# Gated cross-attention on one Trainium2 core: attention of a batch one step later, behind the next batch's transposes, and the x logits of a tile one step ahead of its logits from a

## The chip, the core and the metric

The kernel runs on one core of a Trainium2 chip. The metric is device time in microseconds (us). Three runs of the kernel before took 161.47, 161.52 and 161.88 us; the median is 161.52.

## What is computed

Per batch (16 of them, 112 query rows, 375 memory rows):

```python
memory_proj = einsum('bme,de->bmd', memory, W_mem)            # 375 x 512 from 375 x 256
scores = einsum('bnd,bmd->bnm', x, memory_proj) / sqrt(512)
attn = softmax(scores)
memory_context = einsum('bnm,bmd->bnd', attn, memory_proj)
gate = sigmoid(concat([x, memory_context]) @ W_gate.T + b_gate)
fused = x + gate * memory_context
out = fused * rsqrt(mean(fused**2) + 1e-6) * norm_w
```

## The kernel before

The projection of the memory is folded away. Queries are projected to the 256 memory features (q = x W_mem), the attention yields a, 256 features per row, and the context is a W_mem^T. The part of the gate's logits that comes from the context is a times ww, a product of weights made once at the start.

Most products are made of three f32r matmuls each, of a high and a low part of both operands (high x high, high x low, low x high). ACT makes the high part (a copy that rounds), DVE or POOL the low part (a subtraction), each a semaphore on. Only the transposes of the probabilities and the attention are plain f32 matmuls.

The order of the work is written out by hand for each engine, in a loop over steps b = 1 to 15, and semaphores tie the engines. What PE does in a step, by the functions of the code:

- score(b+1): six matmuls 128x376 into p_scores. ACT may make exp only after DVE's row maximum.
- transpose_probs(b): three transposes of batch b's normalised probabilities into p_probsT; DVE copies them to SBUF (read_probsT).
- logits_from_x(t, (0, 1)): half of the x part of tile t's gate logits, six matmuls 128x512 into bank p_logit[t % 2]. A tile is 128 of the 1792 rows; tile_after(b) gives tile b - 1 for b up to 7, none for b = 8, and tile b - 2 after that.
- in steps 2, 6 and 8 queries(g, 0): the first half of the queries of the next four batches (group g), 12 matmuls 128x448 into p_q.
- attend(b): the attention of batch b into p_aT, 12 matmul records 128x112. ACT and DVE make high and low part of a from it (high_a, low_a).
- logits_from_x(t, (2, 3)): the second half of the x logits.
- in steps 2, 6 and 8 queries(g, 1): the second half of the queries, into a spare logit bank (SPARE_LOGIT).
- logits_from_a(t): six matmuls more into the tile's logit bank; they need aT_ready, that is low_a of the tile's last batch. context(t): six matmuls into p_ctx.

Behind PE, per tile: add_bias (DVE), tanh (ACT), gate_context (DVE), fuse (POOL), square (ACT), root (POOL, two small operations), output (DVE) and a store (SP). DVE's step before is gate_context, neg_row_max, read_probsT, normalise, low_memory, low_a, output, add_bias. low_memory(b+2) waits for ACT's high_memory(b+2), which stands in ACT's queue behind exp and square. POOL also makes the low parts of x of groups 1 to 3 (low_x), the ones that queries(g, 0) waits for, part by part. SP issues loads and stores in order; a load of a memory (load_memN) waits for an older attention.

Of the kernel before, what the change touches and what calls it, by code (L numbers as in the profile page):

```python
# [12 lines left out]
B, N, M, D, E = 16, 112, 375, 512, 256  # L13
R = B * N
GROUP = 4
G = B // GROUP
# [6 lines left out]
XN = 4  # L23
# [6 lines left out]
SPARE_LOGIT = {1: 0, 2: 0, 3: 1}  # L30

HIGH_X_AT = {2: [(2, 0)], 3: [(2, 1)], 5: [(3, 0)], 6: [(3, 1)]}
# [17 lines left out]
def build(nc: bass.Bass, xT, xN, memT, memN, w_mem, w_memT, w_gateT, vecs, out):  # L50
    with ExitStack() as ctx:
# [94 lines left out]
        def _(sp):  # L146
# [50 lines left out]
            for b in range(1, B):  # L197
                before = tile_before(b)
# [8 lines left out]
                if before is not None:  # L207
                    store(before)
                    if before + XN < T:
                        load_rows(before + XN)  # L210
# [5 lines left out]
        def _(pe):  # L216
# [32 lines left out]
            def queries(g, e):  # L249
                if e == 0:  # L250
                    into = p_q
                    pe.wait_ge(q_ready, KE * g)
                else:
                    into = p_logit[SPARE_LOGIT[g]]
                    pe.wait_ge(biased, {1: 1, 2: 5, 3: 6}[g])
                for k in range(KD):
                    if e == 0:
                        pe.wait_ge(xs_lo_ok, KD * (g - 1) + k + 1)
                    mm = q_part(g, e, k, into)
                mm.then_inc(q_made, 1)  # L260
# [51 lines left out]
            def logits_from_x(t, ks):  # L312
                rows = slice(P * t, P * (t + 1))
                if ks[0] == 0:
                    g = (P * (t + 1) - 1) // NG
                    if g:
                        pe.wait_ge(xs_lo_ok, KD * g)
                    if t >= 2:
                        pe.wait_ge(biased, t - 1)
                    if t == 7:  # L320
                        pe.wait_ge(q_ready, KE * G)
                for k in ks:
                    pe.wait_ge(wg_lo_ok, k + 1)
                    three(p_logit[t % 2][:, :], x_hi[:, k, rows], x_lo[:, k, rows], wg_hi[:, k], wg_lo[:, k],
                          k == 0, False)
# [34 lines left out]
            attend(0)  # L360

            for b in range(1, B):
                t = tile_after(b)
                if b + 1 < B:
                    score(b + 1)
                transpose_probs(b)
                if t is not None:
                    logits_from_x(t, (0, 1))
                if b in QUERIES_OF:
                    queries(QUERIES_OF[b], 0)  # L370
                attend(b)
                if t is not None:
                    logits_from_x(t, (2, 3))
                if b in QUERIES_OF:
                    queries(QUERIES_OF[b], 1)
                if t is not None:
                    logits_from_a(t)
                    context(t)

        @block.scalar  # L380
        def _(act):
# [79 lines left out]
            high_a(0)  # L461
# [3 lines left out]
            for b in range(1, B):  # L465
                t, before = tile_after(b), tile_before(b)
                if b + 1 < B:
                    exponentials(b + 1)
                if b == 1:
                    high_a(1)  # L470
                    high_x(1, 0)
                    high_x(1, 1)
                if before is not None:
                    square(before)
                if b + 2 < B:
                    high_memory(b + 2)
                if b in QUERIES_OF:
                    high_q(QUERIES_OF[b], 0, p_q)
                if b > 1:
                    high_a(b)  # L480
                if b in QUERIES_OF:
                    high_q(QUERIES_OF[b], 1, p_logit[SPARE_LOGIT[QUERIES_OF[b]]])
                for g, half in HIGH_X_AT.get(b, ()):
                    high_x(g, half)
                if t is not None:
                    tanh(t)
# [3 lines left out]
        def _(dve):  # L490
# [94 lines left out]
            for b in range(1, B):  # L585
                t, before = tile_after(b), tile_before(b)
                if before is not None:
                    gate_context(before)
                if b + 1 < B:
                    neg_row_max(b + 1)  # L590
                if b > 1:
                    read_probsT(b)
                if b == 1:
                    for e in range(KE):
                        low_ww(e)
                    low_a(1)
# [4 lines left out]
                if b + 1 < B:  # L601
                    normalise(b + 1)
                if b + 2 < B:
                    low_memory(b + 2)
                if b in QUERIES_OF:
                    low_q(QUERIES_OF[b], 0, p_q)
                if b > 1:
                    low_a(b)
                if b in QUERIES_OF:
                    low_q(QUERIES_OF[b], 1, p_logit[SPARE_LOGIT[QUERIES_OF[b]]])  # L610
                if before is not None:
                    output(before)
                if t is not None:
                    add_bias(t)
            gate_context(T - 1)
            output(T - 1)

        @block.gpsimd
        def _(pool):
# [26 lines left out]
            for b in range(1, B):  # L646
                before = tile_before(b)
                if before is not None:
                    fuse(before)
                    root(before)  # L650
                for g, k in LOW_X_AT.get(b, ()):
                    low_x(g, k)
# [36 lines left out]
```

## Time and profile before

| | us |
|---|---|
| median of the runs | 161.52 |
| the profiled execution, its own time | 162.57 |
| its span | 160.8 |
| PE busy | 151.9 |
| weight loads (PEld) busy | 131.8 |
| DVE busy | 92.2 |
| ACT busy | 66.2 |
| POOL busy | 47.9 |

The rows of a timeline give start and duration in us. Matmuls are pipelined: the recorded duration of one (0.39 us for 128x512) overlaps with the next, so the pace is read from start to start. "x12" are twelve instructions in one row. A wait in front of an instruction is printed in brackets with what ended it; a wait of PE that is shorter than the recorded overlap shows only as a later start.

### The profile page before, as it was taken

To read this page: it belongs to the slowest core of one execution; us is meant where nothing else is said; L and a number is where in the kernel's file an instruction comes from. 1 tells how busy PE (TensorE), PEld (TensorE's weight loads), DVE (VectorE), ACT (ScalarE), POOL (GpSimd) and SP (SyncE) were. 2 spreads that over 40 slices of the span, in tenths; PEclk is the share of its full clock that TensorE was granted. 3 is DMA by queue.
4 is the path that set the end of the run, shared out by engine and by line. 5 is a ranking of instruction groups with operands and counts; after the bars stand their busy time and mean duration, and the time that the engine had idled before them with its cause. 6 is when DMAs were issued, how large, how long until landed. Compare 5 with 4: busy or idle time off the path is not lost.

```text
span 160.8 us, 2270 instructions
## 1 busy us (share of the span) xinstructions
PE 151.9 (95%) x808; PEld 131.8 (82%) x808; DVE 92.2 (57%) x168; ACT 66.2 (41%) x139; POOL 47.9 (30%) x61
## 2 busy tenths in 40 slices
PE   7999999999999999999999999999999999999910
PEld 7888988898888888899897997898988887888800
DVE  0878899761775756154466638365565655624411
ACT  3767777352362515361561523251515152322130
POOL 1000005940662753074057500050404031313140
PEclk9999999999999999999999999999999999999995
DMA  5999999910272639461163521851817121010101
GB/s 153 372 399 411 414 402 394 412 68 0 71 260 95 230 82 372 168 217 42 50 205 136 181 80 65 253 200 65 256 72 259 65 67 52 19 47 18 65 0 65
DMA packets 11098, 27.27 MB, mean 170 GB/s; under 512 B 1232, under 2 KB 2256, under 8 KB 11088
## 3 DMA queue, kind: packets, MB, share of 16 engines
q1 hardware_dynamic: 10800, 26.68, 45.9%
q10 hardware_dynamic: 288, 0.46, 0.8%
q8 instruction: 6, 0.10, 0.3%
q14 instruction: 4, 0.03, 0.1%
HBM read 23.46 MB, written 3.67 MB: 169 GB/s over the span
## 4 chain that ended last, share of the span: by engine, by line
PE 95%; DVE 1%; POOL 1%; issue 0%; ACT 0%; POOLq 0%; ACTq 0%; DVEq 0%
PE p_logit L218 14%; PE p_logit L220 14%; PE p_logit L219 14%; PE p_aT L307 13%; PE p_ctx L219 4%; PE p_ctx L218 4%; PE p_ctx L220 4%; PE p_scores L283 4%; PE p_scores L285 3%; PE p_scores L290 3%; PE p_probsT L297 3%; PE p_scores L348 2%; PE p_q L218 2%; PE p_q L219 2%; PE p_q L220 2%; PE p_ctx L265 1%
## 5 line engine op out<-in xcount | busy, mean ns | idle before, releaser
L636 POOL TENSOR_TENSOR wg<-wg 128x512 f32<-128x512 f32 x14 | 18.0, 1288 | 59.6 <-DVE wg L547 59.4
L630 POOL TENSOR_TENSOR x_lo<-x_raw,x_hi 128x448 fp32r<-128x448 f32 x12 | 18.9, 1591 | 36.0 <-ACT x_hi L383 36.0
L307 PEld LDWEIGHTS p_aT<-wq,mem_n 128*128 128x128 f32 x192 | 23.8, 191 | 1.2 <-issue 0.2
L218 PE MATMUL p_logit<-wg_hi,x_hi 128*128 128x512 f32 x56 | 24.4, 435 | 0.2 <-issue 0.2
L307 PE MATMUL p_aT<-wq,mem_n 128*128 128x112 f32 x192 | 23.8, 274 | 0.0
L428 ACT ACTIVATE wg<-wg 128x512 f32<-128x512 f32 x14 | 8.8, 631 | 35.6 <-DVE wg L542 35.6
L220 PE MATMUL p_logit<-wg_lo,x_hi 128*128 128x512 f32 x56 | 22.1, 395 | 0.0
L219 PE MATMUL p_logit<-wg_hi,x_lo 128*128 128x512 f32 x56 | 21.8, 390 | 0.0
L493 DVE TENSOR_TENSOR mem_t_lo<-mem_t,mem_t_hi 128x752 fp32r<-128x752 f32 x16 | 15.0, 940 | 10.5 <-ACT mem_t_hi L383 10.4
L401 ACT ACTIVATE probs<-p_scores,neg_max 112x375 f32<-112x375 f32 x16 | 9.2, 575 | 23.2 <-DVE neg_max L519 23.2
L547 DVE SCALAR_TENSOR_TENSOR wg<-wg,p_ctx 128x512 f32<-128x512 f32 x14 | 9.6, 689 | 12.7 <-PE p_ctx L220 7.3
L542 DVE TENSOR_TENSOR wg<-p_logit,bw 128x512 f32<-128x512 f32 x14 | 9.7, 690 | 12.4 <-PE p_logit L220 12.4
L553 DVE SCALAR_TENSOR_TENSOR wg<-wg,rstd,bw 128x512 f32<-128x512 f32 x14 | 12.2, 872 | 3.2 <-POOL rstd L643 3.1
L383 ACT ACTIVATE mem_t_hi<-mem_t 128x752 fp32r<-128x752 f32 x16 | 13.1, 818 | 0.0
L220 PEld LDWEIGHTS p_logit<-wg_lo,x_hi 128*128 128x128 f32 x56 | 10.5, 187 | 2.5
L432 ACT ACTIVATE wg<-wg 128x512 f32<-128x512 f32 x14 | 8.8, 631 | 7.3 <-POOL wg L636 7.3
L218 PEld LDWEIGHTS p_logit<-wg_hi,x_hi 128*128 128x128 f32 x56 | 10.6, 189 | 1.5 <-issue 0.4
L219 PEld LDWEIGHTS p_logit<-wg_hi,x_lo 128*128 128x128 f32 x56 | 10.6, 190 | 1.3
L218 PE MATMUL p_logit<-ww_hi,aT_hi 128*128 128x512 f32 x28 | 11.3, 404 | 0.0
L219 PE MATMUL p_ctx<-wc_hi,aT_lo 128*128 128x512 f32 x28 | 11.1, 396 | 0.0
L218 PE MATMUL p_ctx<-wc_hi,aT_hi 128*128 128x512 f32 x28 | 11.0, 395 | 0.0
L219 PE MATMUL p_logit<-ww_hi,aT_lo 128*128 128x512 f32 x28 | 11.0, 394 | 0.0
(87 smaller groups left out, 284.8 us busy)
## 6 DMA issues: line engine op xcount, KB each, us to landing
mem_n<-memN SPq DMA_DIRECT2D x16, 384.0 KB, 6.3
mem_t<-memT SPq DMA_DIRECT2D x16, 376.0 KB, 4.0
wg<-xN SPq DMA_DIRECT2D x14, 256.0 KB, 2.7
out<-wg SPq DMA_DIRECT2D x14, 256.0 KB, 2.0
x_raw<-xT SPq DMA_DIRECT2D x3, 896.0 KB, 12.3
wg<-w_gateT SPq DMA_DIRECT2D x4, 512.0 KB, 7.4
wq<-w_mem SPq DMA_DIRECT2D x4, 128.0 KB, 3.9
wc<-w_memT SPq DMA_DIRECT2D x1, 512.0 KB, 10.6
```

Of the source, the lines that this page charges most:

```text
L218: pe.matmul(out, w_hi, m_hi, start=first, stop=False)
L219: pe.matmul(out, w_lo, m_hi, start=False, stop=False)
L220: return pe.matmul(out, w_hi, m_lo, start=False, stop=last)
L307: mm = pe.matmul(p_aT[:, e * N:(e + 1) * N], mem_n[:, b % GROUP, t * E + e * P:t * E + (e + 1) * P], probsT[:, b % 2, t * N:(t + 1) * N], ...
L383: nc.scalar.activation(out, whole, ACT.Copy, scale=scale).then_inc(done, 1)
L401: nc.scalar.activation(probs[0:N, b % 2, 0:M], p_scores[0:N, 0:M], ACT.Exp, bias=neg_max[0:N, b % GROUP:b % GROUP + 1], accum_out=row_sum[ ...
L493: nc.vector.tensor_tensor(out, whole, f32(high), ALU.subtract).then_inc(done, 1)
L542: nc.vector.tensor_tensor(gated[:, t % 2], p_logit[t % 2][:, :], bw[:, 0], ALU.add).then_inc(biased, 1)
L547: nc.vector.scalar_tensor_tensor(out=gated[:, t % 2], in0=gated[:, t % 2], scalar=1.0, in1=p_ctx[t % 2][:, :], op0=ALU.add, op1=ALU.mult)\
L553: nc.vector.scalar_tensor_tensor(out=x_nat[:, t % XN], in0=x_nat[:, t % XN], scalar=rstd[:, t:t + 1], in1=bw[:, 1], op0=ALU.mult, op1=ALU. ...
L630: nc.gpsimd.tensor_tensor(x_lo[:, k, cols], x_raw[:, g % 2, k], f32(x_hi[:, k, cols]), ALU.subtract).then_inc(xs_lo_ok, 1)
L636: nc.gpsimd.tensor_tensor(x_nat[:, t % XN], x_nat[:, t % XN], gated[:, t % 2], ALU.add).then_inc(fused, 1)
```

## The change

Attention of batch b - 1 runs in step b, right behind the transposes of batch b; the loop has a step more (b = 16). In step b the whole x part of tile_after(b) is made, and then logits_from_a and context of the tile before it (tile_before(b)). All that follows PE (gate, fuse, square, root, output, store) runs a step later (tile_gated). The queries use p_q alone, for both halves; the spare logit banks are gone. X logits are made with all products with the high part of wg first. DVE makes low_a ahead of low_memory, and some work of the start is put in another order on ACT and DVE. Last, the output of the last tile but one comes behind the fuse of the last one.

```diff
-SPARE_LOGIT = {1: 0, 2: 0, 3: 1}
-HIGH_X_AT = {2: [(2, 0)], 3: [(2, 1)], 5: [(3, 0)], 6: [(3, 1)]}
+HIGH_X_AT = {1: [(1, 0), (1, 1)], 2: [(2, 0)], 3: [(2, 1)], 5: [(3, 0)], 6: [(3, 1)]}
...
+def tile_gated(b):
+    return tile_before(b - 1) if b > 1 else None
...
             def queries(g, e):
-                if e == 0:
-                    into = p_q
-                    pe.wait_ge(q_ready, KE * g)
-                else:
-                    into = p_logit[SPARE_LOGIT[g]]
-                    pe.wait_ge(biased, {1: 1, 2: 5, 3: 6}[g])
+                pe.wait_ge(q_ready, KE * g + e)
...
             def transpose_probs(b):
                 pe.wait_ge(probs_ready, b + 1)
+                if b:
+                    pe.wait_ge(probsT_ready, b)
...
-                    if t == 7:
-                        pe.wait_ge(q_ready, KE * G)
...
             score(1)
-            attend(0)
-            for b in range(1, B):
-                t = tile_after(b)
+            logits_from_x(0, (0, 1))
+            for b in range(1, B + 1):
+                t, before = tile_after(b) if b < B else None, tile_before(b)
                 if b + 1 < B:
                     score(b + 1)
-                transpose_probs(b)
-                if t is not None:
-                    logits_from_x(t, (0, 1))
-                if b in QUERIES_OF:
-                    queries(QUERIES_OF[b], 0)
-                attend(b)
-                if t is not None:
-                    logits_from_x(t, (2, 3))
-                if b in QUERIES_OF:
+                if b < B:
+                    transpose_probs(b)
+                if b == 6:
+                    queries(2, 0)
+                attend(b - 1)
+                if b == 8:
+                    queries(3, 0)
+                if b == 1:
+                    logits_from_x(0, (2, 3))
+                    logits_from_x(1, (0, 1))
+                elif b == 2:
+                    logits_from_x(1, (2, 3))
+                elif b == B:
+                    logits_from_x(T - 1, (2, 3))
+                elif t == T - 1:
+                    logits_from_x(t, (0, 1))
+                elif t is not None:
+                    logits_from_x(t, (0, 1, 2, 3))
+                if b == 2:
+                    queries(1, 0)
+                if before is not None:
+                    logits_from_a(before)
+                if b in (2, 6):
                     queries(QUERIES_OF[b], 1)
-                if t is not None:
-                    logits_from_a(t)
-                    context(t)
+                if before is not None:
+                    context(before)
+                if b == 8:
+                    queries(3, 1)
...
@@ vector @@
+            low_wg(0)
             read_probsT(0)
-            low_wg(0)
             neg_row_max(1)
+            low_wg(1)
             low_memory(2)
             normalise(1)
-            low_wg(1)
-            low_wg(2)
-            low_a(0)
-            read_probsT(1)
-            low_wg(3)
...
             gate_context(T - 1)
+            dve.wait_ge(fused, T)
+            output(T - 2)
             output(T - 1)
```

On PE, step 4 before, from the last x logits of its first half to its first logits from a; the transposes (p_probsT) stand six rows ahead of it (p_aT is the attention, p_logit from x_hi and x_lo the x logits, p_logit from aT_hi the logits from a):

```order
L220 MATMUL p_logit<-wg_lo,x_hi 128x512
L307 MATMUL p_aT<-wq,mem_n 128x112 x6
L218 MATMUL p_logit<-wg_hi,x_hi 128x512
L219 MATMUL p_logit<-wg_hi,x_lo 128x512
L220 MATMUL p_logit<-wg_lo,x_hi 128x512
L218 MATMUL p_logit<-wg_hi,x_hi 128x512
L219 MATMUL p_logit<-wg_hi,x_lo 128x512
L220 MATMUL p_logit<-wg_lo,x_hi 128x512
L218 MATMUL p_logit<-ww_hi,aT_hi 128x512
```

and the same step of the change, from its transposes on:

```order
L298 MATMUL p_probsT<-ident,probs 128x112 x3
L308 MATMUL p_aT<-wq,mem_n 128x112 x6
L323 MATMUL p_logit<-wg_hi,x_hi 128x512
L324 MATMUL p_logit<-wg_hi,x_lo 128x512
L323 MATMUL p_logit<-wg_hi,x_hi 128x512
L324 MATMUL p_logit<-wg_hi,x_lo 128x512
L323 MATMUL p_logit<-wg_hi,x_hi 128x512
L324 MATMUL p_logit<-wg_hi,x_lo 128x512
L323 MATMUL p_logit<-wg_hi,x_hi 128x512
L324 MATMUL p_logit<-wg_hi,x_lo 128x512
L327 MATMUL p_logit<-wg_lo,x_hi 128x512 x4
L222 MATMUL p_logit<-ww_hi,aT_hi 128x512
```

The attention has moved up to the transposes, it is that of the batch before, and all twelve x logits stand between it and the logits from a.

On DVE, the same step before, from the row maximum of batch 5 on (mem_t_lo is the low part of a memory, aT_lo that of a):

```order
L519 TENSOR_REDUCE neg_max<-p_scores 112x1
L534 COPY wq<-p_probsT 128x336
L525 RECIPROCAL row_inv<-row_sum 112x1
L527 TENSOR_SCALAR probs<-probs,row_inv 112x375
L493 TENSOR_TENSOR mem_t_lo<-mem_t,mem_t_hi 128x752
L493 TENSOR_TENSOR aT_lo<-p_aT,aT_hi 128x2x112
L553 SCALAR_TENSOR_TENSOR wg<-wg,rstd,bw 128x512
```

and of the change:

```order
L531 TENSOR_REDUCE neg_max<-p_scores 112x1
L546 COPY wq<-p_probsT 128x336
L537 RECIPROCAL row_inv<-row_sum 112x1
L539 TENSOR_SCALAR probs<-probs,row_inv 112x375
L505 TENSOR_TENSOR aT_lo<-p_aT,aT_hi 128x2x112
L505 TENSOR_TENSOR mem_t_lo<-mem_t,mem_t_hi 128x752
L565 SCALAR_TENSOR_TENSOR wg<-wg,rstd,bw 128x512
```

The low part of a has moved ahead of the low part of the memory.

On DVE at the start, before, behind the copy of the first transposes (wg_lo are the four low parts of wg):

```order
L534 COPY wq<-p_probsT 128x336
L493 TENSOR_TENSOR wg_lo<-wg,wg_hi 128x512
L519 TENSOR_REDUCE neg_max<-p_scores 112x1
L493 TENSOR_TENSOR mem_t_lo<-mem_t,mem_t_hi 128x752
L525 RECIPROCAL row_inv<-row_sum 112x1
L527 TENSOR_SCALAR probs<-probs,row_inv 112x375
```

and of the change:

```order
L505 TENSOR_TENSOR wg_lo<-wg,wg_hi 128x512
L546 COPY wq<-p_probsT 128x336
L531 TENSOR_REDUCE neg_max<-p_scores 112x1
L505 TENSOR_TENSOR wg_lo<-wg,wg_hi 128x512
L505 TENSOR_TENSOR mem_t_lo<-mem_t,mem_t_hi 128x752
L537 RECIPROCAL row_inv<-row_sum 112x1
L539 TENSOR_SCALAR probs<-probs,row_inv 112x375
```

The second low part of wg now lies between the row maximum of batch 1 and the normalisation of batch 1.

## Rows read from the trace of the kernel before

**Rows 1.** The page, part 4: the chain that ended last, by engine.
```profile
PE 95%; DVE 1%; POOL 1%; issue 0%; ACT 0%; POOLq 0%; ACTq 0%; DVEq 0%
```
**Rows 2.** The chain of waits in step 3: start, duration, engine, tile and line.
```profile
42.91 0.29 PE p_probsT L297 x3
...
43.68 0.23 PE p_logit L220
...
44.60 1.32 PE p_aT L307 x12
```
**Rows 3.** Timeline of PE, step 3: start, duration, instruction; x logits to logits from a.
```profile
46.93 0.39 PE L220 MATMUL p_logit<-wg_lo,x_hi 128*128 128x512 f32 x1
47.31 0.47 PE L218 MATMUL p_logit<-ww_hi,aT_hi 128*128 128x512 f32 x1
47.62 0.39 PE L219 MATMUL p_logit<-ww_hi,aT_lo 128*128 128x512 f32 x1
```
**Rows 4.** Timeline of DVE, step 3: the two low parts before that join.
```profile
45.92 0.94 DVE L493 TENSOR_TENSOR mem_t_lo<-mem_t,mem_t_hi 128x752 fp32r<-128x752 f32 x1 [1.07 <-ACT mem_t_hi L383]
46.78 0.38 DVE L493 TENSOR_TENSOR aT_lo<-p_aT,aT_hi 128x224 fp32r<-128x224 f32 x1
```
**Rows 5.** Timeline of PE: transposes to x logits in step 3, and in step 9.
```profile
42.75 0.45 PE L297 MATMUL p_probsT<-ident,probs 112*128 112x112 f32 x3
...
43.29 0.40 PE L219 MATMUL p_logit<-wg_hi,x_lo 128*128 128x512 f32 x1
...
96.79 0.45 PE L297 MATMUL p_probsT<-ident,probs 112*128 112x112 f32 x3
...
97.72 0.39 PE L219 MATMUL p_logit<-wg_hi,x_lo 128*128 128x512 f32 x1
```
**Rows 6.** The page, part 5: weight loads of the attention; busy, mean ns, idle.
```profile
L307 PEld LDWEIGHTS p_aT<-wq,mem_n 128*128 128x128 f32 x192 | 23.8, 191 | 1.2 <-issue 0.2
```
**Rows 7.** Timeline of DVE at the start, in front of the second transposes.
```profile
18.38 0.68 DVE L493 TENSOR_TENSOR wg_lo<-wg,wg_hi 128x512 fp32r<-128x512 f32 x1
18.98 0.55 DVE L519 TENSOR_REDUCE neg_max<-p_scores 112x1 f32<-112x375 f32 x1
19.44 0.93 DVE L493 TENSOR_TENSOR mem_t_lo<-mem_t,mem_t_hi 128x752 fp32r<-128x752 f32 x1
20.29 0.15 DVE L525 RECIPROCAL row_inv<-row_sum 112x1 f32<-112x1 f32 x1
20.48 0.41 DVE L527 TENSOR_SCALAR probs<-probs,row_inv 112x375 f32<-112x375 f32 x1
```
**Rows 8.** Timeline of PE: transposes and attention of batch 1, last queries part, step 2.
```profile
21.42 0.45 PE L297 MATMUL p_probsT<-ident,probs 112*128 112x112 f32 x3
...
23.11 1.49 PE L307 MATMUL p_aT<-wq,mem_n 128*128 128x112 f32 x12
...
33.16 0.36 PE L218 MATMUL p_q<-x_hi,wq_hi 128*128 128x448 f32 x1
```
**Rows 9.** Timeline, step 2: first matmul behind the queries, and their low part.
```profile
38.92 0.40 PE L218 MATMUL p_logit<-ww_hi,aT_hi 128*128 128x512 f32 x1
...
39.70 0.62 DVE L513 SCALAR_TENSOR_TENSOR q_lo<-p_logit,q_hi 128x448 fp32r<-128x448 f32 x1 [3.30 <-ACT q_hi L383]
```
**Rows 10.** Timeline of ACT and POOL: high and low parts of x of group 1.
```profile
24.88 1.78 ACT L383 ACTIVATE x_hi<-x_raw 128x896 fp32r<-128x896 f32 x2
26.56 0.83 ACT L383 ACTIVATE mem_t_hi<-mem_t 128x752 fp32r<-128x752 f32 x1
...
25.98 5.88 POOL L630 TENSOR_TENSOR x_lo<-x_raw,x_hi 128x448 fp32r<-128x448 f32 x4 [24.51 <-ACT x_hi L383]
```
**Rows 11.** Instructions of tile x_raw: POOL's low parts, ns min/median/max, first and last start.
```profile
L630 POOL TENSOR_TENSOR x_lo<-x_raw,x_hi x12: 1154/1601/2120, 26.0 to 85.8; 128x448 fp32r<-128x448 f32 x12
```
**Rows 12.** Timeline of POOL and DVE behind the last matmul.
```profile
156.31 0.19 POOL L640 TENSOR_SCALAR mean<-sq_sum 128x1 f32<-128x1 f32 x1 [0.84 <-ACT wg L432]
...
157.17 0.75 DVE L553 SCALAR_TENSOR_TENSOR wg<-wg,rstd,bw 128x512 f32<-128x512 f32 x1 [3.10 <-POOL rstd L643]
```

More of the change, by code:

```diff
@@ L206, in _ @@
                     load_memN(b + 3)
[L207 to L210, printed above, removed]
+                if gated_last is not None:
+                    store(gated_last)
+                    if gated_last + XN < T:
+                        load_rows(gated_last + XN)
             store(T - 1)
@@ L258, in queries @@
                         pe.wait_ge(xs_lo_ok, KD * (g - 1) + k + 1)
-                    mm = q_part(g, e, k, into)
+                    mm = q_part(g, e, k, p_q)
                 mm.then_inc(q_made, 1)
@@ L319, in logits_from_x @@
                         pe.wait_ge(biased, t - 1)
-                    if t == 7:
-                        pe.wait_ge(q_ready, KE * G)
+                for k in ks:
+                    pe.wait_ge(wg_hi_ok, k + 1)
+                    pe.matmul(p_logit[t % 2][:, :], x_hi[:, k, rows], wg_hi[:, k], start=(k == 0), stop=False)
+                    pe.matmul(p_logit[t % 2][:, :], x_lo[:, k, rows], wg_hi[:, k], start=False, stop=False)
                 for k in ks:
                     pe.wait_ge(wg_lo_ok, k + 1)
-                    three(p_logit[t % 2][:, :], x_hi[:, k, rows], x_lo[:, k, rows], wg_hi[:, k], wg_lo[:, k],
-                          k == 0, False)
+                    pe.matmul(p_logit[t % 2][:, :], x_hi[:, k, rows], wg_lo[:, k], start=False, stop=False)
             def logits_from_a(t):
@@ L460, in _ @@
                 high(ww_hi[:, e], p_ww[e][:, :], ww_hi_ok)
-            high_a(0)
             act.wait_ge(ld_wc, 16)
             high(wc_hi[:, :, :], wc[:, :, :], wc_hi_ok, 0.5)
-            for b in range(1, B):
-                t, before = tile_after(b), tile_before(b)
+            for b in range(1, B + 1):
+                before, gated_last = tile_before(b), tile_gated(b)
                 if b + 1 < B:
                     exponentials(b + 1)
[L469 to L474, printed above, removed]
+                if b == 6:
+                    high_q(2, 0, p_q)
+                high_a(b - 1)
+                if gated_last is not None:
+                    square(gated_last)
                 if b + 2 < B:
                     high_memory(b + 2)
+                if b in (2, 8):
+                    high_q(QUERIES_OF[b], 0, p_q)
+                if before is not None:
+                    tanh(before)
                 if b in QUERIES_OF:
[L478 to L482, printed above, removed]
+                    high_q(QUERIES_OF[b], 1, p_q)
                 for g, half in HIGH_X_AT.get(b, ()):
                     high_x(g, half)
-                if t is not None:
-                    tanh(t)
             square(T - 1)
@@ L600, in _ @@
                         .then_inc(wc_lo_ok, 1)
-                if b + 1 < B:
-                    normalise(b + 1)
-                if b + 2 < B:
+                if 1 < b < B - 2:
                     low_memory(b + 2)
-                if b in QUERIES_OF:
[L606 to L614, printed above, removed]
+                if gated_last is not None and b < B:
+                    output(gated_last)
+                if b in (2, 8):
+                    low_q(QUERIES_OF[b], 0, p_q)
+                if before is not None:
+                    add_bias(before)
+                if b in QUERIES_OF:
+                    low_q(QUERIES_OF[b], 1, p_q)
             gate_context(T - 1)
+            dve.wait_ge(fused, T)
+            output(T - 2)
             output(T - 1)
@@ L644, in root @@
                     .then_inc(rstd_made, 1)
[L646 to L650, printed above, removed]
+            for b in range(1, B + 1):
+                gated_last = tile_gated(b)
+                if gated_last is not None:
+                    fuse(gated_last)
+                    root(gated_last)
                 for g, k in LOW_X_AT.get(b, ()):
```

25 lines of the change are left out of this document (17 added, 8 removed).

## The prediction

> **What bounds the kernel.** I read the page first: the chain that ended last is 95% PE [rows 1], and in the timeline of PE one matmul follows another almost everywhere. Neither kernel differs from the other in the number or the shapes of matmuls, so only three things can move the time: PE's waits, the joins between kinds of matmul, and what stands before PE's first and behind its last instruction. The start is the same up to the first transposes. So I looked in the timeline for places where PE starts later than its pace allows. The pace comes from the chain: 0.23 us for a 128x512 matmul, 0.29 for the three transposes of a batch, 1.32 for an attention [rows 2]. The profiled execution took 162.57 us with a span of 160.8, so 1.8 us lie around the span; it stands 1.05 above the median of 161.52, and I carry only the difference over to the median. A measurement of this kernel can tell 0.3%, 0.48 us, from no change.
>
> I write A(b) for the attention of batch b, T(b) for its transposes, X(t) for the x logits of tile t, La(t) and C(t) for its logits from a and its context, Q(g,e) for a half of the queries of group g.
>
> **Gain 1: the joins X to La.** In step 3 PE goes from X to La from 46.93 to 47.62 in two matmuls, 0.69 us where 0.46 is the pace [rows 3]: 0.15 to 0.22 of waiting, and the first matmul after a wait takes 0.31 instead of 0.23. Cause: only half of X (1.4 us) lies between A(b) and La, and on DVE the low part of a, which La needs, is queued behind the low part of a memory, which itself had waited 1.07 us for ACT [rows 4]. Its end (47.16) to PE's start (47.31) is 0.15, the price I use for DVE to PE. Steps 7 and 13 show the same join; three times 0.23 is **0.69 us**. After the change the whole of X(t) lies between A(b-1) and La, 12 matmuls or 2.8 us, and the low part of a stands ahead of that of the memory, so the cover doubles and the queue in front shrinks. I take the whole 0.69. Should it return, it is at most what it was.
>
> **Gain 2: X(7).** In step 9 PE needs 0.93 from the first transpose to the second matmul of X(7), against 0.54 where nothing is late [rows 5]. X(7) waits there for the last queries to leave its logit bank. They now go into p_q, so the wait has no cause left: **0.39 us**.
>
> **Gain 3: kinds of matmul.** The transposes and the attention are plain f32, the rest is f32r. In the undisturbed join 0.54 is 0.29 + 0.23 and 0.02 more [rows 2, 5]. T followed by A makes one such join less in each of 15 steps: at most 15 x 0.02 = 0.3. No row shows A right behind T. Attentions follow each other at 1.32/12 = 0.11, transposes at 0.29/3 = 0.097, so if a transpose before an attention takes the attention's pace, 0.013 is lost again, 0.007 a step remains: **0.1 us**. The other end is a loss: the weight load of an attention is recorded at 0.19 us [rows 6]; were all of it that a transpose does not cover exposed, 15 x (0.19 - 0.097) = 1.4 us would be lost. I take 0.1, because attentions at 0.11 hide that same load from each other.
>
> **Loss 1: the start.** DVE now makes the low part of wg 1 between the row maximum of batch 1 and the memory, and the normalised batch 1 that T(1) waits for comes later: maximum at 18.98, then 0.46 (to the next start), wg 0.60, memory 0.85, reciprocal 0.19, normalise 0.41 [rows 7], and 0.15 to PE: 21.64. T(1) stood at 21.42 [rows 8]. Loss **0.22 us**. PE's other waits there (for exp, for wg 1) lie inside this one, as six matmuls of X(0) (1.4) replace A(0) (1.3) in front of it. Bounds 0.1 to 0.5, by whether the 0.15 and one DVE start shift.
>
> **Loss 2: one bank for the queries.** Q(1,1) now waits until Q(1,0) has been read out of p_q by ACT and DVE. From the end of a queries' product to the end of its low part: 38.92 to 39.70 + 0.62 = 40.32, 1.40 us [rows 9]; with 0.15 to PE 1.55. Between them stands La(0), 6 x 0.23 = 1.39. The rest, 0.16, and the slow first matmul, 0.08, make **0.25 us**, between 0 and 0.5. In groups 2 and 3 an A, an X and a La, or a La and a C, lie between (2.8 us or more): nothing. The scores that need the second half come after C and two score matmuls, 1.39 + 0.34 = 1.73 against the 1.55: nothing, but only 0.2 to spare; if that goes, 0.1 a group.
>
> **Edits at nothing.** X in another order (all wg high parts first) has the same matmuls, and asks for wg low later. T's new wait (probs read from PSUM) is for work a whole step back. Gate, fuse, square, root and output of a tile run one step later on DVE, POOL and ACT: PE's C two tiles on has more than a step of cover. On SP a memN load waits for an attention that is one step later, with a store and a load of rows queued behind it; memN is read four steps on, the rows as late; without that cover A would wait for it. The x load of group 2, queued behind the first such memN, is first read at the end of step 2. The last two tiles: below.
>
> **Sum.** -0.69 - 0.39 - 0.10 + 0.22 + 0.25 = -0.71 us: 161.52 - 0.71 = **160.8**, and a span of about 160.1.
>
> **Rivals.** *POOL comes too late for Q(1,0).* Relative to T(1), A(0) and A(1) now stand before Q(1,0) where A(1), La(0) and C(0) stood: 12 x 0.23 - 1.32 = 1.44 earlier; less the 0.22, the last part of Q(1,0), at 33.16 before, is due at 31.94 [rows 8]. It needs the four low parts of x on POOL, 25.98 to 31.86 before [rows 10]. These start after ACT's high parts, which now come behind high_a(0) and a memory: A(0) starts at 21.64 + 0.29 = 21.93 where A(1) started at 23.11, 1.18 earlier, the memory takes 0.83 of it, so POOL starts 0.35 earlier, at 25.63, and with 5.88 and 0.15 is done at 31.66, 0.28 in time. It decides at 1.54 us an operation: these four took 1.47, the twelve have a median of 1.60 and a worst of 2.12 [rows 11]. At the median PE waits 0.24 + 0.08: **161.1**; at the worst 2.4: 163.2. For it: DVE's work beside these four changes. Against: it is no more of it. "SBUF — State Buffer" of the Trainium skill, section "SBUF: two separate sides", says that a DVE operation with two SBUF inputs and a POOL operation that reads SBUF block each other for the whole instruction. The trace agrees that POOL's same operation spreads from 1.15 to 2.12, which by that rule is DVE's doing, so the rule speaks against this change wherever DVE's and POOL's work comes to lie together anew. By the rows of these four operations the sum stays at -0.71; by the rule, with a blocked operation as slow as the worst, it is +1.7.
>
> *The attention's load is not hidden behind a transpose* (slower): place, each of 15 steps; price 0.093 each; time 160.8 + 0.1 + 1.4 = **162.3**. It undoes the gain from 0.05 us a step on. For it: the load is recorded at twice a transpose. Against: attentions follow at 0.11 with the same loads.
>
> *The tail.* The output of the last tile but one now runs on DVE between the last tile's fuse and its own output, beside POOL's root. Fuse ends at 155.47 (156.31 less 0.84), an output takes 0.75, so DVE is free at about 156.3, POOL's mean starts at 156.31 and the last output at 157.17 [rows 12]: it fits by a hair on POOL and by 0.9 on DVE. If POOL were held for the whole output, up to 0.75: 160.8 + 0.75 = **161.5**.
>
> *The waits come back elsewhere*: PE runs so close behind DVE and ACT that what it no longer waits for at La it waits for at the next transposes or scores. Then no more than the 0.7 is given back: **161.5**. Against: between the scores of a batch and its transposes lies as much PE work as before.
>
> **How the numbers follow.** Forecast 0.57. POOL 0.17 (0.12 of it up to the median's price or a little over, within 0.3%; 0.05 near the worst, slower). Load not hidden 0.08, slower. Tail 0.08 and waits elsewhere 0.10, both within 0.3%. Faster (below 161.04) 0.57, same 0.30, slower (above 162.00) 0.13. The forecast's own range is from all bounds on the good side (-0.69 - 0.39 - 0.3 + 0.1 + 0: 160.2) to 161.0. The range of 8 in 10 starts at 160.2, goes up over the rivals within 0.3% to 161.9 and leaves out the slower ones.
>
> **What would show it.** Right: the joins X to La at the pace of 0.46 for two matmuls; no late X(7); T(1) near 21.6; Q(1,1) some 0.2 late; T to A with no gap beyond 0.11. Wrong: Q(1,0) with a late last part while POOL's low parts run past 31.9; an attention of over 1.4 us behind transposes; POOL's mean more than 0.9 behind the last fuse; or any wait of PE in steps 4 to 14, where I expect none.

## The result, and the profile after

The kernel after took 160.89 us (median of 22 runs, 160.37 to 161.62), the one before 161.64 beside it on the same chip (22 runs, 161.33 to 162.41): a ratio of 0.9949, 95% interval 0.9936 to 0.9961. By that ratio it is 0.82 us less (0.63 to 1.03; the medians alone differ by 0.75), where the prediction summed to 0.71 less.

| | before | after |
|---|---|---|
| the profiled execution, its own time | 162.57 | 160.46 |
| its span | 160.8 | 158.7 |
| PE busy | 151.9 | 150.0 |
| PEld busy | 131.8 | 130.8 |
| DVE busy | 92.2 | 95.8 |
| ACT busy | 66.2 | 65.5 |
| POOL busy | 47.9 | 46.9 |

The page of after still ends in a chain that is nearly all PE, as [rows 1]; the attention's weight loads are as long as in [rows 6], and POOL's spread is that of [rows 11]. The last line is from the instructions of tile x_raw (ns min/median/max).

```profile
PE 94%; DVE 2%; POOL 1%; ACT 0%; POOLq 0%; issue 0%; ACTq 0%; DVEq 0%
...
L308 PEld LDWEIGHTS p_aT<-wq,mem_n 128*128 128x128 f32 x192 | 22.8, 192 | 0.1
```
```profile
L644 POOL TENSOR_TENSOR x_lo<-x_raw,x_hi x12: 1144/1604/2149, 24.2 to 80.9; 128x448 fp32r<-128x448 f32 x12
```

**Which stretch to compare.** The two profiled spans differ by 2.1 us, far more than the runs do, and 1.3 of that isn't the change's. PE's first matmuls are the same in both programs, and still the first ones with 448 columns go from start to start at 0.37 us in the trace of before and at 0.20 in that of after. The timeline of PE, before:

```profile
5.32 0.57 PE L231 MATMUL p_aT<-x_hi,wq_hi 128*128 128x448 f32 x1
5.69 0.57 PE L235 MATMUL p_q<-x_hi,wq_lo 128*128 128x448 f32 x1
```

and after (the rest of the rows of this timeline are read below, step by step):

```profile
4.98 0.36 PE L235 MATMUL p_aT<-x_hi,wq_hi 128*128 128x448 f32 x1
5.19 0.36 PE L239 MATMUL p_q<-x_hi,wq_lo 128*128 128x448 f32 x1
...
18.40 0.97 PE L327 MATMUL p_logit<-wg_lo,x_hi 128*128 128x512 f32 x2
...
20.25 0.51 PE L298 MATMUL p_probsT<-ident,probs 112*128 112x112 f32 x3
...
32.39 0.40 PE L224 MATMUL p_logit<-ww_lo,aT_hi 128*128 128x512 f32 x1
32.68 0.47 PE L222 MATMUL p_q<-x_hi,wq_hi 128*128 128x448 f32 x1
...
45.87 0.45 PE L298 MATMUL p_probsT<-ident,probs 112*128 112x112 f32 x3
...
47.43 0.48 PE L323 MATMUL p_logit<-wg_hi,x_hi 128*128 128x512 f32 x1
...
49.35 1.08 PE L327 MATMUL p_logit<-wg_lo,x_hi 128*128 128x512 f32 x4
50.26 0.40 PE L222 MATMUL p_logit<-ww_hi,aT_hi 128*128 128x512 f32 x1
50.50 0.40 PE L223 MATMUL p_logit<-ww_hi,aT_lo 128*128 128x512 f32 x1
...
94.05 0.45 PE L298 MATMUL p_probsT<-ident,probs 112*128 112x112 f32 x3
94.33 1.50 PE L308 MATMUL p_aT<-wq,mem_n 128*128 128x112 f32 x12
95.61 0.48 PE L323 MATMUL p_logit<-wg_hi,x_hi 128*128 128x512 f32 x1
```

How many of these first matmuls go at 0.37 changes from one profiled execution to the next: none to six in the eleven traces of this document. The kernels with the start of before and those with the start of after alike begin T(0) at 16.0 to 16.2 with none at 0.37 and at 17.0 to 17.5 with five or six. So no span of one execution can be set against one of another (more on this pace in the last section). I therefore compare the **PE segment**, from the first of T(0) to the end of the last matmul; the windows of the trace give it (columns: length, then busy time and instructions of PE, PEld, DVE, ACT and POOL, granted clock, DMA share, GB/s). Before, and after:

```profile
17.47:153.27 135.80, 135.51 (x739) 117.31 (x737) 79.99 (x145) 54.39 (x117) 45.15 (x51) 1.00 0.43 155
```
```profile
16.17:151.15 134.98, 134.90 (x739) 117.35 (x737) 83.00 (x144) 53.80 (x117) 44.21 (x51) 1.00 0.45 157
```

The same 739 matmuls in 135.80 us and in 134.98: **0.82 less**, the size that the runs show. From the last matmul to the end of the span both take 7.5.

**Where the 0.82 comes from.** Read start to start in the two timelines of PE:

- X to La: late by 0.23, 0.21 and 0.29 in steps 3, 7 and 13 before, nowhere after. In step 4 above, 49.35 plus four times 0.23 is 50.27, where La starts. Worth 0.73. The low part of a is done at 48.48, 1.8 before it is needed, where it came 0.15 before PE's start in [rows 4]. Rows of DVE, below.
- X(7): gone. From the transposes of step 9 to the attention 0.28, from there to X 1.28, both at pace, against the 0.93 of [rows 5]. Worth 0.41.
- T, A and X: below, nothing.
- The start: T(0) to T(1) takes 20.25 - 16.17 = 4.08, in [rows 8] and the window above 21.42 - 17.47 = 3.95. Lost 0.13.
- Q(1,1): 32.68 - 32.39 = 0.29 for a matmul of 0.23, and its first matmul slow. Lost 0.16.

-0.73 - 0.41 + 0.13 + 0.16 is -0.85; 0.03 is what the readings leave over. No other wait of PE is left behind the start.

DVE of after, at the start, in step 2 (the low part of the queries, as [rows 9]), in step 4, and in the tail with POOL (as [rows 12]); ahead of it ACT's and POOL's parts of x, as [rows 10]:

```profile
17.68 0.55 DVE L531 TENSOR_REDUCE neg_max<-p_scores 112x1 f32<-112x375 f32 x1 [0.30 <-PE p_scores L289]
18.14 0.68 DVE L505 TENSOR_TENSOR wg_lo<-wg,wg_hi 128x512 fp32r<-128x512 f32 x1
18.74 0.93 DVE L505 TENSOR_TENSOR mem_t_lo<-mem_t,mem_t_hi 128x752 fp32r<-128x752 f32 x1
...
19.78 0.41 DVE L539 TENSOR_SCALAR probs<-probs,row_inv 112x375 f32<-112x375 f32 x1
...
23.11 1.79 ACT L399 ACTIVATE x_hi<-x_raw 128x896 fp32r<-128x896 f32 x2
24.21 5.47 POOL L644 TENSOR_TENSOR x_lo<-x_raw,x_hi 128x448 fp32r<-128x448 f32 x4 [22.74 <-ACT x_hi L399]
...
32.00 0.62 DVE L525 SCALAR_TENSOR_TENSOR q_lo<-p_q,q_hi 128x448 fp32r<-128x448 f32 x1 [0.89 <-ACT q_hi L399]
...
48.09 0.39 DVE L505 TENSOR_TENSOR aT_lo<-p_aT,aT_hi 128x224 fp32r<-128x224 f32 x1
49.42 0.94 DVE L505 TENSOR_TENSOR mem_t_lo<-mem_t,mem_t_hi 128x752 fp32r<-128x752 f32 x1 [0.94 <-ACT mem_t_hi L399]
50.28 1.64 DVE L565 SCALAR_TENSOR_TENSOR wg<-wg,rstd,bw 128x512 f32<-128x512 f32 x1
...
152.09 1.26 POOL L650 TENSOR_TENSOR wg<-wg 128x512 f32<-128x512 f32 x1 [2.52 <-DVE wg L559]
153.39 0.75 DVE L565 SCALAR_TENSOR_TENSOR wg<-wg,rstd,bw 128x512 f32<-128x512 f32 x1 [1.44 <-POOL wg L650]
154.20 0.19 POOL L654 TENSOR_SCALAR mean<-sq_sum 128x1 f32<-128x1 f32 x1 [0.84 <-ACT wg L448]
155.05 0.75 DVE L565 SCALAR_TENSOR_TENSOR wg<-wg,rstd,bw 128x512 f32<-128x512 f32 x1 [0.91 <-POOL rstd L657]
```

### The profile page after: what moved, and what is told of

It is laid out like the page before. It is cut to its first block, busy times and chain, and to the rows that moved or that the text cites. A ratio compares the mean times of both kernels' runs of the same rounds, so it can differ in the third digit from the quotient of the medians.

```text
span 158.7 us, 2285 instructions
## 1 busy us (share of the span) xinstructions
PE 150.0 (95%) x808; PEld 130.8 (82%) x808; DVE 95.8 (60%) x168; ACT 65.5 (41%) x139; POOL 46.9 (30%) x61
## 4 chain that ended last, share of the span: by engine, by line
PE 94%; DVE 2%; POOL 1%; ACT 0%; POOLq 0%; issue 0%; ACTq 0%; DVEq 0%
PE p_aT L308 13%; PE p_logit L327 8%; PE p_logit L323 8%; PE p_logit L324 8%; PE p_logit L222 4%; PE p_ctx L223 4%; PE p_ctx L224 4%; PE p_ctx L222 4%; PE p_logit L224 4%; PE p_logit L223 4%; PE p_scores L282 3%; PE p_scores L289 3%; PE p_scores L284 3%; PE p_q L222 3%; PE p_q L223 3%; PE p_q L224 3%
## 5 line engine op out<-in xcount | busy, mean ns | idle before, releaser
L644 POOL TENSOR_TENSOR x_lo<-x_raw,x_hi 128x448 fp32r<-128x448 f32 x12 | 18.2, 1538 | 34.8 <-ACT x_hi L399 34.8
L444 ACT ACTIVATE wg<-wg 128x512 f32<-128x512 f32 x14 | 8.8, 632 | 40.8 <-DVE wg L554 40.8
L323 PE MATMUL p_logit<-wg_hi,x_hi 128*128 128x512 f32 x56 | 23.3, 416 | 0.0
L308 PEld LDWEIGHTS p_aT<-wq,mem_n 128*128 128x128 f32 x192 | 22.8, 192 | 0.1
L565 DVE SCALAR_TENSOR_TENSOR wg<-wg,rstd,bw 128x512 f32<-128x512 f32 x14 | 14.1, 1005 | 5.0 <-POOL rstd L657 3.5
L327 PE MATMUL p_logit<-wg_lo,x_hi 128*128 128x512 f32 x56 | 15.9, 394 | 0.1
L531 DVE TENSOR_REDUCE neg_max<-p_scores 112x1 f32<-112x375 f32 x16 | 8.8, 548 | 4.1 <-PE p_scores L289 4.0
L224 PE MATMUL p_ctx<-wc_lo,aT_hi 128*128 128x512 f32 x28 | 11.1, 395 | 0.0
```

The lines of the kernel that those rows point to most:

```text
L224: return pe.matmul(out, w_hi, m_lo, start=False, stop=last)
L308: mm = pe.matmul(p_aT[:, e * N:(e + 1) * N], mem_n[:, b % GROUP, t * E + e * P:t * E + (e + 1) * P], probsT[:, b % 2, t * N:(t + 1) * N], ...
L323: pe.matmul(p_logit[t % 2][:, :], x_hi[:, k, rows], wg_hi[:, k], start=(k == 0), stop=False)
L327: pe.matmul(p_logit[t % 2][:, :], x_hi[:, k, rows], wg_lo[:, k], start=False, stop=False)
L565: nc.vector.scalar_tensor_tensor(out=x_nat[:, t % XN], in0=x_nat[:, t % XN], scalar=rstd[:, t:t + 1], in1=bw[:, 1], op0=ALU.mult, op1=ALU. ...
L644: nc.gpsimd.tensor_tensor(x_lo[:, k, cols], x_raw[:, g % 2, k], f32(x_hi[:, k, cols]), ALU.subtract).then_inc(xs_lo_ok, 1)
```

## The experiments

The trace shows that the waits are gone, not which part of the change took them. The change moves the attention (so that X covers the way to La twice as long), and it reorders DVE. My theory for the joins was both; the runs below try the parts.

**One line of DVE's order, in the kernel before.** The low part of a ahead of that of the memory; nothing else of the change.

```diff
-                if b + 2 < B:
+                if b == 1:
                     low_memory(b + 2)
...
                 if b > 1:
                     low_a(b)
+                if 1 < b < B - 2:
+                    low_memory(b + 2)
```

> The kernel before, with one edit on DVE: from step 2 on the low part of a is made ahead of the low part of the memory. Nothing moves on PE. Queue theory (the late joins from x logits to logits from a in steps 3, 7 and 13 came from the low part of a standing behind that of the memory): all three joins fall to the pace, 0.46 us for two matmuls, and the time falls by 0.7 us (ratio about 0.996), as much as this term is worth in the change. Cover theory (only the moved attention, with twelve matmuls in front of the logits from a, takes the wait away): the joins stay late and the time stays (ratio 1.000). The late x logits of tile 7 in step 9 stay in both, 0.4 us.

Measured: 161.04 against 161.90, ratio 0.9956 (0.9939 to 0.9973); PE segment 135.15, 0.65 less. All three late joins are gone. Step 3, timelines of PE and DVE:

```profile
46.05 0.39 DVE L493 TENSOR_TENSOR aT_lo<-p_aT,aT_hi 128x224 fp32r<-128x224 f32 x1 [1.50 <-ACT aT_hi L383]
46.35 1.35 DVE L493 TENSOR_TENSOR mem_t_lo<-mem_t,mem_t_hi 128x752 fp32r<-128x752 f32 x1
```
```profile
46.62 0.40 PE L220 MATMUL p_logit<-wg_lo,x_hi 128*128 128x512 f32 x1
46.86 0.39 PE L218 MATMUL p_logit<-ww_hi,aT_hi 128*128 128x512 f32 x1
```

With half of X as cover (1.4 us), the low part of a ends at 46.44, 0.42 before La. So the queue made the wait, and it goes without more cover.

**The last queries in the other bank, in the kernel before.** The other wait, X(7), without moving the attention.

```diff
-SPARE_LOGIT = {1: 0, 2: 0, 3: 1}
+SPARE_LOGIT = {1: 0, 2: 0, 3: 0}
...
-                    pe.wait_ge(biased, {1: 1, 2: 5, 3: 6}[g])
+                    pe.wait_ge(biased, {1: 1, 2: 5, 3: 7}[g])
...
-                    if t == 7:
+                    if t == 8:
```

> The kernel before, with one edit on PE's banks: the second half of the last queries goes into logit bank 0 instead of 1, so tile 7 in step 9 no longer waits for it, and tile 8 a step later does. If the wait of tile 7 came from the bank alone, the first transpose of step 9 to the second matmul of its x logits falls from 0.93 to 0.54 us and the time by 0.4 us (ratio 0.9975). Rival: another wait stands right behind it (for the low part of the queries, or for the bias of tile 6), and 0.2 us or less is won. The three late joins stay in both.

Measured: 161.77 against 161.90, ratio 1.0001 (0.9983 to 1.0018). X(7) starts on time, and the attention behind it is late by the same 0.4. Timeline of PE and DVE, step 9:

```profile
97.78 0.40 PE L220 MATMUL p_logit<-wg_lo,x_hi 128*128 128x512 f32 x1
98.38 0.89 PE L307 MATMUL p_aT<-wq,mem_n 128*128 128x112 f32 x6 [0.20 <-DVE wq L534]
```
```profile
96.07 0.62 DVE L513 SCALAR_TENSOR_TENSOR q_lo<-p_logit,q_hi 128x448 fp32r<-128x448 f32 x1 [2.24 <-ACT q_hi L383]
96.61 0.74 DVE L553 SCALAR_TENSOR_TENSOR wg<-wg,rstd,bw 128x512 f32<-128x512 f32 x1
97.27 0.54 DVE L519 TENSOR_REDUCE neg_max<-p_scores 112x1 f32<-112x375 f32 x1
97.73 0.50 DVE L534 COPY wq<-p_probsT 128x336 f32<-128x336 f32 x1
```

DVE has four operations in a row and the copy of the transposes, which the attention needs, is the last of them. The bank was one of two things in the way.

**Both of these.** Edits of the last two runs together.

> The kernel before with both edits, the low part of a first and the other bank, and the attention where it was. If the gains of the change are these two waits and nothing else, they add up: 0.7 + 0.4 = 1.1 us, ratio 0.993, which is below the change (0.995), since this kernel has neither the change's wait of the second half of the first queries (0.16 us in its profile) nor its later second transposes. If the moved attention has a gain of its own (a join between kinds of matmul less in each step, 0.1 to 0.3 us), this kernel does no better than the change.

Measured: 160.98, ratio 0.9957 (0.9937 to 0.9977), PE segment 135.18: what the first alone gives, not the sum of two gains. The bank adds nothing while the attention stays.

**The change with the old order on DVE.** The attention moved, the cover 2.8 us, but low_memory ahead of low_a from step 2 on.

```diff
+                if 1 < b < B - 2:
+                    low_memory(b + 2)
                 low_a(b - 1)
...
-                if 1 < b < B - 2:
-                    low_memory(b + 2)
```

> The change, with one edit on DVE: from step 2 on the low part of the memory is again made ahead of that of a. PE's order is the change's, with twelve matmuls between attention and logits from a. Queue theory: the memory's low part waits for ACT, which makes its high part behind exp and square, so the low part of a now comes about 0.5 us or more too late for the logits from a in each of some ten steps: 3 to 7 us slower than the change (ratio to before 1.015 to 1.04). Cover theory: twelve matmuls (2.8 us) are enough whatever stands in front: no change beside the change (0.995).

Measured: 166.84, ratio 1.031 (1.0286 to 1.0333). La is late by some 0.6 us in nine steps. PE's waits (us in all, times, longest), and the timelines of PE and DVE at the last of the nine:

```profile
PE p_logit L222 <- DVE aT_lo L505: 3.7, 9, 0.7
```
```profile
134.29 0.47 PE L222 MATMUL p_logit<-ww_hi,aT_hi 128*128 128x512 f32 x1 [0.37 <-DVE aT_lo L505]
```
```profile
132.90 0.94 DVE L505 TENSOR_TENSOR mem_t_lo<-mem_t,mem_t_hi 128x752 fp32r<-128x752 f32 x1 [1.46 <-ACT mem_t_hi L399]
133.76 0.38 DVE L505 TENSOR_TENSOR aT_lo<-p_aT,aT_hi 128x224 fp32r<-128x224 f32 x1
```

ACT's high part of a is made at 131.54 (131.18 and 0.36), so the low part could run then; it stands behind the memory, which waits for ACT until 132.90. Twice the cover doesn't pay for that order: with the attention moved, it alone lengthens the PE segment from 134.98 to 140.67.

It isn't the old queue of both engines, though. One edit that the list of the change leaves out is ACT's: in every step it now makes the high part of a ahead of the square and of the memory, where the kernel before makes it behind both. This run keeps that, so DVE asks first for what ACT makes last. In step 10, where ACT has no square to make, the same order on DVE costs nothing: the low part of a is done at 107.64, and La starts at 107.85, at its pace. A moved attention with the old order on both engines was not run. As an estimate from rows: before, step 13 takes 2.71 from the start of the square to the end of the low part of a (131.91 to 134.62); in step 4 of after ACT is free for the square at 47.32, which makes 50.03, ahead of La at 50.26. So the doubled cover alone may be enough in such a step; that it isn't, is not shown.

**The change with the attention between the two halves of X**, in steps 3 to 7 and 9 to 14, as before the change: half the cover, and T is followed by X again.

```diff
+                split = 2 < b < B and t is not None and t < T - 1
+                if split:
+                    logits_from_x(t, (0, 1))
                 attend(b - 1)
...
-                elif t is not None:
-                    logits_from_x(t, (0, 1, 2, 3))
+                elif split:
+                    logits_from_x(t, (2, 3))
```

> The change, with the attention of the batch before not behind the transposes but between the halves of the x logits, in steps 3 to 7 and 9 to 14: six matmuls (1.4 us) stand between it and the logits from a instead of twelve, and each of these steps has a join between kinds of matmul more. DVE's order is the change's, the low part of a first. Queue theory, and joins at nothing (in the profiles before and after, transposes, attention and twelve x logits take 4.415 and 4.416 us a step): the attention ends 4.1 us into the step, the low part of a is ready at 5.2, the logits from a want it at 5.4, so nothing waits and the time is the change's (ratio to before 0.995). If the join is worth 0.02 us each: 0.2 us slower than the change (0.996). Cover theory: the joins to the logits from a are late again in some or all of eleven steps, 0.2 us each: 0.5 to 2 us slower (0.998 to 1.007).

Measured: 161.85 against 161.64, ratio 1.0012 (0.999 to 1.0033), PE segment 136.00, 1.02 more than after. No La is late, and no join costs more. One wait that none of the theories named makes the loss: score(11), right behind step 9. Timelines of PE and ACT:

```profile
98.42 0.62 PE L327 MATMUL p_logit<-wg_lo,x_hi 128*128 128x512 f32 x2
99.42 0.42 PE L282 MATMUL p_scores<-mem_t_hi,q_hi 128*112 128x376 f32 x1 [0.37 <-ACT mem_t_hi L402]
```
```profile
97.68 0.36 ACT L402 ACTIVATE aT_hi<-p_aT 128x224 fp32r<-128x224 f32 x1 [1.08 <-PE p_aT L308]
97.93 0.62 ACT L451 ACTIVATE wg<-wg 128x512 f32<-128x512 f32 x1
...
98.54 0.82 ACT L402 ACTIVATE mem_t_hi<-mem_t 128x752 fp32r<-128x752 f32 x1
```

ACT makes the memory behind the high part of a, which now comes half of X later (in after the memory starts at 97.10). Step 9 has neither La nor C, so the scores come 2.8 us sooner than in other steps.

**The same, but step 9 as in the change.**

```diff
-                split = 2 < b < B and t is not None and t < T - 1
+                split = 2 < b < B and b != 9 and t is not None and t < T - 1
...
+                elif t is not None:
+                    logits_from_x(t, (0, 1, 2, 3))
```

> As the run with the attention between the two halves of the x logits (steps 3 to 7 and 10 to 14), but step 9 keeps the order of the change (attention right behind the transposes, then all x logits). Theory of ACT's queue: the 0.95 us that score(11) lost in step 9 came from high_memory(11) standing behind a high_a that was half a batch of x logits later in a step that has neither logits from a nor context. Then this wait is gone, high_memory(11) stands near its place in the change (97.1 in its profile), no wait of PE over 0.3 us is left behind the first transposes, and the time is that of the change: ratio 0.994 to 0.997, from the first transposes to the last matmul 134.9 to 135.2. Rival, that the place of the attention itself costs (its joins, or a cover of 1.4 us that is too thin in some steps): part of the loss stays, spread over the steps or in late logits from a, ratio 0.998 or more, segment 135.5 or more. Second rival: the wait comes back in step 10, whose attention is now one half later than that of step 9: score(12) late by up to 0.9, ratio 1.00.

Measured: 161.01 against 161.66, ratio 0.9958 (0.9939 to 0.9977), PE segment 135.05, within 0.1 of after, and no wait behind the start that after hasn't. So apart from step 9 the place of the attention is worth less than 0.1 us.

**The second low part of wg on POOL, in the change**: the start's loss. DVE's operation goes to POOL, with a semaphore of its own.

```diff
-            low_wg(1)
...
+            pool.wait_ge(wg_hi_ok, 2)
+            nc.gpsimd.tensor_tensor(wg_lo[:, 1], wg[:, 1], f32(wg_hi[:, 1]), ALU.subtract).then_inc(wg_lo1_ok, 1)
```

> The change, with the second low part of wg made on POOL, which is idle at the start, instead of DVE. If the start waits for DVE's chain from the row maximum of batch 1 over that low part and the memory's to the normalised batch 1, both waits go (0.25 us at the first x logits, 0.05 at the second transposes): from the first to the second transposes 3.8 us instead of 4.08, and 0.3 us less in all (ratio to before 0.993). Rival: POOL's operation (1.3 us) and DVE's hold each other up at the shared port, or exp comes too late for the scores of batch 2, and less than 0.1 us is won.

Measured: 160.60 against 161.64, ratio 0.9934 (0.991 to 0.9959); PE segment 134.81, 0.17 less than after, not 0.3: T(0) to T(1) takes 3.95 again (16.98 to 20.93), but score(2) now starts 0.16 behind its pace and with a slow first matmul. By the code and the time it waits for exp, which ACT ends at 19.65, PE starting at 19.83; the profile names no releaser there. The low part on POOL:

```profile
16.86 2.05 POOL L645 TENSOR_TENSOR wg_lo<-wg,wg_hi 128x512 fp32r<-128x512 f32 x1 [15.38 <-ACT wg_hi L403]
```

**This, and Q(1,1) in a bank of its own**: it takes p_ctx[1], free in step 2, ACT and DVE read it from there, and the context of tile 1 waits for the queries.

```diff
-                pe.wait_ge(q_ready, KE * g + e)
+                into = p_ctx[1] if (g, e) == (1, 1) else p_q
+                if into is p_q:
+                    pe.wait_ge(q_ready, KE * g + e)
...
+                if t == 1:
+                    pe.wait_ge(q_ready, KE * 2)
```

> The change with two edits: the second low part of wg on POOL, and the second half of the first queries into the second context bank, which is free in step 2, instead of the bank of the first half. If the 0.16 us before those queries are the wait for that one bank, they go, and nothing takes their place until the context of tile 1 a step later: 0.3 + 0.15 us less than the change (ratio to before 0.992). Rival: the wait comes back at the scores of batch 4, which need both halves: 0.3 us alone.

Measured: 160.89 against 161.64, ratio 0.9943 (0.992 to 0.9966); PE segment 134.63. Q(1,1) starts at La's pace:

```profile
33.15 0.40 PE L225 MATMUL p_logit<-ww_lo,aT_hi 128*128 128x512 f32 x1
33.38 0.36 PE L223 MATMUL p_ctx<-x_hi,wq_hi 128*128 128x448 f32 x1
```

By the segment the two losses are won back, 0.35 us; by the runs neither kernel can be told from after.

**Three edits of the kernel before, and the attention not moved.** Low part of a first, the other bank, and the output ahead of the last queries' low part on DVE, so that the copy of the transposes isn't fourth in a row. The first two edits are those above; this is the third.

```diff
-                if b in QUERIES_OF:
-                    low_q(QUERIES_OF[b], 1, p_logit[SPARE_LOGIT[QUERIES_OF[b]]])
                 if before is not None:
                     output(before)
+                if b in QUERIES_OF:
+                    low_q(QUERIES_OF[b], 1, p_logit[SPARE_LOGIT[QUERIES_OF[b]]])
```

> The kernel before, attention where it was, with three edits of order: the low part of a first, the last queries' second half into logit bank 0, and on DVE the output of a tile ahead of the low part of the second half of the queries. If in step 9 with the other bank alone the attention waited for the copy of the transposes because DVE made that low part, an output (0.65 us) and a row maximum before it, this wait of 0.43 us goes with the output, the first matmul of the x logits of tile 7 starts behind the transposes, and the whole gain of the change comes without a moved attention: 1.0 to 1.1 us less than before (ratio 0.9935). Rival: the attention still waits for the low part of the queries and the row maximum, and the time is that of the two edits (0.996).

Measured: 160.77 against 161.64, ratio 0.9935 (0.991 to 0.9959); PE segment 134.73, 1.07 less than before. The attention of step 9 is on time, since its copy runs at 96.16, right behind the row maximum:

```profile
96.87 0.40 PE L220 MATMUL p_logit<-wg_lo,x_hi 128*128 128x512 f32 x1
97.10 1.49 PE L307 MATMUL p_aT<-wq,mem_n 128*128 128x112 f32 x12
```

The whole gain is to be had without the change's main move, and without its two losses at the start. That this kernel is faster than after isn't shown: the intervals of the ratios overlap.

## Why the prediction was right, step by step

The total and the list of waits held; the reasons for two of the gains were only half right. By the readings above the terms make -0.85: gain 3 was put 0.1 too high and the two losses together 0.18 too high. That these errors pull the sum of -0.71 in opposite ways is luck.

- **Gain 1**, 0.69: measured 0.73. The prediction gave two causes, the doubled cover and the shorter queue. The queue alone does it (the first run). What the cover does alone isn't shown: the fourth run has DVE's old order, but against ACT's new one, an edit that the prediction didn't cost.
- **Gain 2**, 0.39: measured 0.41. But "the wait has no cause left" is true only since the attention of step 9 no longer stands behind the copy of that step's transposes. With the bank alone the wait goes there (second run). What stood next in DVE's queue was not costed.
- **Gain 3**, 0.1: measured 0. T and A of step 4 take 47.43 - 45.87 = 1.56. Before, T takes 0.22 to X and A 1.26 behind X, a sum of 1.48, and each of the two X halves 1.47, where the whole of X now takes 2.83 to 2.86: 4.40 to 4.43 before where no La is late, 4.39 to 4.42 after. The whole X saves 0.08 to 0.11 on two halves; T takes 0.07 longer to the attention than to X, and the attention up to 0.02 longer. The rival, that A's weight load isn't hidden behind a transpose, falls: 0.095 from the last transpose to A in all fourteen steps where A stands right behind it (step 6 has queries between).
- **Loss 1**, 0.22: measured 0.13. DVE's rows came as summed (from the maximum to the end of the normalisation 2.51, as forecast), but from there to PE it takes 0.06 (20.19 to 20.25), not 0.15. The wait for wg (the two matmuls at 18.40 take 0.97, where two at pace take 0.62) lies inside it, as said. Taking it off DVE won this 0.13 and no more, because score(2) then waits.
- **Loss 2**, 0.25: measured 0.16, by the same term: low part done at 32.62, PE at 32.68.
- **POOL too late for Q(1,0)**: no. POOL is done at 24.21 + 5.47 = 29.68, and the last part of Q(1,0) starts at 30.62, at its pace: 0.94 in time where 0.28 was forecast. Of the 0.66, 0.41 is that these four operations took 5.47 and not 5.88, 0.12 that POOL started earlier behind T(0) (8.04, forecast 8.16), and the rest the 0.15 set aside for the way to PE.
- **The tail**: no. POOL's mean stands 0.84 behind the fuse and the last output follows as in [rows 12]; DVE's output of the tile before ends at 154.14, 0.9 early.
- **Waits elsewhere**: none in steps 4 to 14 of after. They exist, as the second, fourth and fifth runs show: one step away in DVE's or ACT's queue.

## What to carry to other kernels

When one engine is 95% of the chain, look at the order in the queues of the engines behind it before moving its own work: here one operation that was ready, queued behind one that waited for a third engine, was four fifths of the gain (0.65 of 0.82 us of the PE segment). A wait that is taken away at one place is gone only if the next consumer in the same queue had room; walk the queue on by one before booking it. Nor is an order good or bad by itself: the low part of the memory ahead of that of a costs nothing in most steps of the kernel before, and 5.7 us in the fourth run, where ACT makes the memory last. Set a queue beside the order of the engine that feeds it. And set traces of one program against each other over a stretch that both run alike, not span against span.

## What the runs showed of the hardware

- The pace of the first matmuls. At 0.37 and at 0.20 us for 448 columns, 1.8 to 1, near the ratio of TensorE's two levels, 1.2 and 2.4 GHz. The granted clock of these stretches reads 1.00 in both traces, but the trace's own record of that clock begins later: at 7.19 in before, where the matmuls at 0.37 end (7.18), and at 4.63 in after, ahead of the first at 4.71, each time with full clock. A stretch without a record is counted as full. In all eight traces that have matmuls at 0.37 the record begins in the last of them or at its end, and in the three that have none ahead of the first. So these matmuls are those ahead of the grant of full clock; their own level isn't on record, and what decides when the grant comes wasn't tried (PE begins the same sixteen small matmuls at 1.03 in both). With six at 0.37 T(0) starts at 17.47, with none at 16.17 (after) or 16.04 (the third run). In each of the eleven profiled executions the time is the start of T(0), the PE segment and 9.30 to 9.36 more, so what differs between them lies in the first two; that the spread of 1.1 to 1.25 us among all the runs of each kernel is this too is likely, not shown.
- From DVE's end to PE I read two prices: 0.06 (normalisation, queries, 20.19 to 20.25 and 32.62 to 32.68) and 0.15 (the low part of a in [rows 3, 4]; the same in the fourth run, 134.14 to 134.29; the copy of the transposes in the second, 98.23 to 98.38). Before X(7) in the kernel before it's 0.27 (the low part of the queries ends at 97.15, PE starts at 97.42). What decides wasn't tried.
- POOL's subtraction of 128x512 took 2.05 beside a busy DVE, where its fuse of the same size takes 1.27 on the mean; and DVE's output took 1.64 at 50.28 beside two low parts of x on POOL, 0.75 at the end. "SBUF — State Buffer" of the Trainium skill, section "SBUF: two separate sides", has a DVE operation with two SBUF inputs and a POOL operation that reads SBUF block each other for a whole instruction; the trace agrees in kind. DVE is busy 3.6 us more after the change, and no wait of PE in steps 3 to 15 comes of it.
